# Graph network, five layers: histogram tables stored in pairs, a reordered layer boundary, and 14 extra matmuls after each layer's sums

**Profiler page.** One profiled execution on the slowest core, in us unless ns is written; L12 is line 12 of the kernel. 1 busy time (PEld: TensorE's weight loads), 2 busy tenths in 40 slices (PEclk: granted clock), 3 DMA queues, 4 the chain that ended last, 5 costly groups with the idle time before them and its releaser, 6 DMA issues.

```text
span 1176.4 us, 17922 instructions
## 1 busy us (share of the span) xinstructions
PE 1043.6 (89%) x6780; PEld 604.2 (51%) x6780; DVE 495.4 (42%) x843; ACT 271.6 (23%) x569; POOL 112.4 (10%) x85
## 2 busy tenths in 40 slices
PE   4978865557999997999997999997999997999995
PEld 4977854444644444644444644444644444644444
DVE  6577897976321125521125521125521216511115
ACT  4400077876200013300013300013300003300002
POOL 4005067670000000000000000000000000000000
PEclk9999987997999998999998999998999998999997
DMA  7815020001000000000000000000000000000006
GB/s 273 358 24 43 21 30 9 10 1 45 1 9 18 9 9 11 18 15 11 9 9 10 18 16 10 9 9 10 18 18 9 9 9 10 0 18 9 9 9 219
DMA packets 38331, 39.81 MB, mean 34 GB/s; under 512 B 19541, under 2 KB 32753, under 8 KB 37408
## 3 DMA queue, kind: packets, MB, share of 16 engines
q1 hardware_dynamic: 37584, 37.18, 10.1%
q0 software_dynamic: 720, 2.29, 1.2%
HBM read 34.63 MB, written 4.84 MB: 34 GB/s over the span
## 4 chain that ended last, share of the span: by engine, by line
PE 70%; DVE 3%; DMA 1%; ACT 1%; issue 1%; DVEq 0%
PE bank L1306 46%; PE bank L1293 9%; PE bank L1275 8%; PE bank L1318 7%; DMA work<-dst_factor_dram 1%; DVE countsT L1166 1%; DVE work L1099 0%; DVE work L1059 0%; PE bank L1256 0%; ACT hs L1180 0%; ACT hT L1187 0%; DVE hT L1158 0%; DVE stats L1109 0%; DVE small L1139 0%; ACT hT L1216 0%
## 5 line engine op out<-in xcount | busy, mean ns | idle before, releaser
L1306 PE MATMUL bank<-countsT,hs 128*128 (+1 forms) x3000 | 559.1, 348 | 0.0
L1306 PEld LDWEIGHTS bank<-countsT,hs 128*128 128x128 f16 x3000 | 259.5, 98 | 295.0
L1099 DVE TENSOR_TENSOR work<-bank,work 128x512 f32<-128x512 f32 (+1 forms) x70 | 43.6, 623 | 466.9 <-PE bank L1306 448.7
L1216 ACT ACTIVATE hT<-work,small 128x512 f32 (+2 forms) x70 | 46.8, 668 | 610.3 <-DVE work L1104 610.3
L1275 PE MATMUL bank<-work,hT 128*128 128x256 f16 (+1 forms) x750 | 108.0, 286 | 29.0 <-DVE hT L1069 29.0
L1293 PE MATMUL bank<-countsT,hs 128*128 128x512 f16 x500 | 127.4, 380 | 0.0
L1275 PEld LDWEIGHTS bank<-work,hT 128*128 128x128 f16 (+1 forms) x750 | 75.6, 102 | 68.5 <-DVE hT L1069 32.5
L800 PE MATMUL bank<-hT 128*128 128x125 f16 x625 | 51.7, 243 | 45.2 <-DVE hT L737 31.1
L1045 DVE SCALAR_TENSOR_TENSOR hs<-bank,dcol,hs 128x256 f16<-128x256 f32 (+1 forms) x125 | 59.9, 482 | 69.2 <-ACT hs L1206 67.6
L1318 PE MATMUL bank<-hT,work 128*128 (+2 forms) x420 | 84.3, 352 | 0.0
L866 ACT CAST countsT<-bank 128x500 f16<-128x500 f32 (+1 forms) x157 | 78.6, 597 | 20.1 <-PE bank L800 19.9
(11 more groups left out here) (166 smaller groups left out, 576.8 us busy)
## 6 DMA issues: line engine op xcount, KB each, us to landing
countsT<-src_lane_dram SPq DMA_DIRECT2D x7, 1920.0 KB, 19.8
work<-dst_factor_dram SPq DMA_DIRECT2D x30, 256.0 KB, 3.2
hs<-in_x SPq DMA_DIRECT2D x1, 3072.0 KB
work<-in_L_gnn_mlp_w SPq DMA_DIRECT2D x5, 512.0 KB, 3.9
countsT<-in_x SPq DMA_DIRECT2D x4, 640.0 KB, 6.6
out<-countsT SPq DMA_DIRECT2D x4, 640.0 KB
edge_weight<-hT SPq DMA_DIRECT2D x7, 120.0 KB, 1.7
hT<-in_edge_attr SPq DMA_DIRECT2D x1, 826.9 KB
```

Source lines behind the costliest of these rows:

```text
L1216: nc.scalar.activation(hT3[:, h, bass.ds(c * CH, width(c))], summed[:, h, 0:width(c)], ACT.Relu, bias=bias_now[:, h:h + 1]).then_inc(s_rel ...
L1306: last = nc.tensor.matmul(banks[h][:, 0:w], hs4[:, i, s, h * P:(h + 1) * P], countsT[:, bass.ds(c * CH + i * NP, w)], start=(i == 0 and s ...
```

**Starting point.**

| what | us |
| --- | --- |
| median of 3 runs | 1174.79 (1174.31 to 1176.73) |
| the profiled execution, its own time | 1178.15 |
| its span in the trace | 1176.4 |
| TensorE matmul busy (PE) | 1043.6, 89% of the span |
| VectorE busy (DVE) | 495.4, 42% |
| ScalarE busy (ACT) | 271.6, 23% |
| share of the chain that ended last: PE | 70% |
| sums over the counts (L1306), 3000 matmuls | 559.1 |
| 100 of them, 512 columns each, in the chain of waits | 21.58 |
| lookup matmuls (L598), 128x128 weights, 25 columns, 840 | 58.7 |
| count-matrix matmuls (L800), 128x128 weights, 125 columns, 625 | 51.7 |

**Reference program.**

```python
h = relu(layernorm(x))
deg = segment_sum(ones, dst)                 # the histogram of dst
dinv = deg ** -0.5
norm = dinv[src] * dinv[dst]
for l in range(5):
    edge_fea = concat([attr[:, 3:] @ ew1[l], attr[:, 0:3] @ ew2[l]])
    agg = segment_sum(norm[:, None] * (h[src] + edge_fea), dst)
    h = relu(concat([h, agg], 1) @ mlp_w[l] + mlp_b[l])
    mu, var = h.mean(0), h.var(0)
    h = (h - mu) * rsqrt(var + 1e-5) * bn_g[l] + bn_b[l]
    if l != 4: h = relu(h)
out = x + h
```

**Modification.** The histogram's one-hot tables are stored as pairs of edges: for each pair and digit, two neighbouring elements. The tail's destination factors are loaded once into a tile of their own. The batch statistics' chain is rearranged: the first aggregate runs before the second half's statistics, ScalarE's square root reads the variances with epsilon as its bias, and the sequence for scale and shift has one link less. The copy of the bias moves behind the first feature pieces. A message runs its high-half matmuls as soon as the high half is there (`s_hhi`) and the low-half ones when that is (`s_norm`). `own(0)` runs after the first three messages instead of after all sums of chunk 0. After the last sums of each layer, 14 matmuls of 512 columns write a bank that the next message overwrites.

```diff
-        oh_lo = early(EP, 2 * HCH * LO).rearrange("p (b v t) -> p b v t", b=2, v=LO)
-        oh_hi = early(EP + 2 * HCH * LO, 2 * HCH * HI).rearrange("p (b v t) -> p b v t", b=2, v=HI)
+        oh_lo = early(EP, 2 * HCH * LO).rearrange("p (b m v s) -> p b m v s", b=2, v=LO, s=2)
+        oh_hi = early(EP + 2 * HCH * LO, 2 * HCH * HI).rearrange("p (b m v s) -> p b m v s", b=2, v=HI, s=2)
...
                     for oh, digit, size in ((oh_lo, dst_lo, LO), (oh_hi, dst_hi, HI)):
-                        last = nc.vector.tensor_tensor(oh[:, b], digit_of[:, 0:size], digit[:, bass.ds(t0, HCH)]
-                                                       .unsqueeze(1).broadcast_to([P, size, HCH]), ALU.is_equal)
+                        own = digit[:, bass.ds(t0, HCH)].rearrange("p (m s) -> p m s", s=2)
+                        last = nc.vector.tensor_tensor(
+                            oh[:, b], digit_of[:, 0:size].unsqueeze(1).broadcast_to([P, HCH // 2, size, 2]),
+                            own.unsqueeze(2).broadcast_to([P, HCH // 2, size, 2]), ALU.is_equal)
...
-                            last = nc.tensor.matmul(banks[0][0:LO, 0:HI], oh_lo[:, b, :, t], oh_hi[:, b, :, t],
+                            last = nc.tensor.matmul(banks[0][0:LO, 0:HI], oh_lo[:, b, t // 2, :, t % 2], oh_hi[:, b, t // 2, :, t % 2],
...
                 weights_in(0)
+                sp.dma_start(tail_factor[:, :], dst_factor_dram[LAST * CH:LAST * CH + TAIL_CH].partition_broadcast(P)).then_inc(s_tf, 16)
+                sp.wait_ge(s_tf, 16)
...
-                    factors_in(l * NCH + LAST, LAST)
...
-                    dve.wait_ge(s_hhi, (l - 1) * NPC + q + 1)
+                    dve.wait_ge(s_hhi, l * NPC + q + 1)
...
-                    nc.vector.tensor_copy(bias_now, aff[:, 0, bass.ds(l * HALVES, HALVES)])
                     if not first:
                         low_features(l, 0)
                         low_features(l, 1)
                         affine(l, 2)
+                    nc.vector.tensor_copy(bias_now, aff[:, 0, bass.ds(l * HALVES, HALVES)])
...
-                        if h == 0:
-                            dve.wait_ge(s_df, 16 * n + 16)
-                        nc.vector.tensor_tensor(summed[:, h, 0:w], banks[h][:, 0:w], dst_factor[:, 0:w],
+                        if w < CH:
+                            factor = tail_factor[:, 0:w]
+                            dve.wait_ge(s_tf, 16)
+                        else:
+                            factor = dst_factor[:, 0:w]
+                            if h == 0:
+                                dve.wait_ge(s_df, (l * LAST + c) * 16 + 16)
+                        nc.vector.tensor_tensor(summed[:, h, 0:w], banks[h][:, 0:w], factor,
...
-                    chunk_stats(n0 + LAST, LAST, 0, TAIL)
+                    chain(chunk_stats(n0 + LAST, LAST, 0, TAIL))
+                    nc.vector.memset(bn_shift, 0.0)
+                    nc.vector.bn_aggr(bn_mv[:, 0], stats4[:, 0].rearrange("p c s -> p (c s)"))
                     chain(chunk_stats(n0 + LAST, LAST, 1, TAIL))
-                    nc.vector.memset(bn_shift, 0.0)
-                    for f in range(HALVES):
-                        last = nc.vector.bn_aggr(bn_mv[:, f], stats4[:, f].rearrange("p c s -> p (c s)"))
-                    chain(last)
-                    nc.vector.tensor_scalar(bn_v, bn_mv[:, :, 1], EPS, None, ALU.add).then_inc(s_bnvar, 1)
+                    nc.vector.memset(bn_less, 0.0)
+                    nc.vector.bn_aggr(bn_mv[:, 1], stats4[:, 1].rearrange("p c s -> p (c s)")).then_inc(s_bnvar, 1)
                     dve.wait_ge(s_bnvar, l + 1)
+                    nc.vector.tensor_scalar(bn_v, bn_mv[:, :, 1], EPS, None, ALU.add)
+                    chain(nc.vector.tensor_scalar(bn_less, bn_mv[:, :, 0], -1.0, None, ALU.mult))
                     dve.wait_ge(s_bnroot, l + 1)
                     cols = bass.ds(l * HALVES, HALVES)
-                    newton(bn_v, bn_r, bn_t, aff[:, 1, cols], bn_scale, chain)
-                    chain(nc.vector.scalar_tensor_tensor(bn_t, bn_mv[:, :, 0], -1.0, bn_scale, ALU.mult, ALU.mult))
-                    chain(nc.vector.tensor_tensor(bn_shift, bn_t, aff[:, 2, cols], ALU.add))
+                    chain(nc.vector.reciprocal(bn_r, bn_r))
+                    nc.vector.tensor_tensor(bn_gain, bn_r, aff[:, 1, cols], ALU.mult)
+                    chain(nc.vector.scalar_tensor_tensor(bn_t, bn_r, -0.5, bn_v, ALU.mult, ALU.mult))
+                    chain(nc.vector.tensor_tensor(bn_t, bn_t, bn_r, ALU.mult))
+                    chain(nc.vector.scalar_tensor_tensor(bn_scale, bn_t, 1.5, bn_gain, ALU.add, ALU.mult))
+                    for f in range(HALVES):
+                        last = nc.vector.scalar_tensor_tensor(bn_shift[:, f:f + 1], bn_scale[:, f:f + 1], bn_less[:, f:f + 1],
+                                                              aff[:, 2, bass.ds(l * HALVES + f, 1)], ALU.mult, ALU.add)
+                    chain(last)
...
-                    nc.scalar.activation(bn_r, bn_v, ACT.Sqrt).then_inc(s_bnroot, 1)
+                    nc.scalar.activation(bn_r, bn_mv[:, :, 1], ACT.Sqrt, bias=eps_now[:, :]).then_inc(s_bnroot, 1)
...
-                    if block_piece(i) is not None:
-                        pe.wait_ge(s_norm, l * NPC + block_piece(i) + 1)
-                    for f in range(HALVES):
-                        for s, ws in PASSES:
+                    for s in range(2):
+                        if piece is not None:
+                            pe.wait_ge((s_hhi, s_norm)[s], l * NPC + piece + 1)
+                        for f in range(HALVES):
+                            for ws in range(2 - s):
...
                     for i in range(MB):
                         message(l, i)
+                    own(0)
                     for i in range(BLOCKS):
...
-                    n0 = l * NCH
-                    own(0)
                     own(LAST)
...
                     sums(n0 + LAST, LAST, 0)
                     sums(n0 + LAST, LAST, 1)
+
+                    for i in range(BUSY):
+                        nc.tensor.matmul(banks[5][:, 0:CH], hs4[:, 0, 0, 0:P], hs[:, 2 * D:2 * D + CH], start=True, stop=True)
```

More of the change, by code:

```diff
@@ L56, in gnn_program @@
     MB = 3
+    BUSY = 14
     TB = 4
@@ L77, in gnn_program @@
     assert NP >= N and NP % GCH == 0 and TAIL_CH <= LO and EP >= E + CAP and BLOCKS * P >= N and D == 2 * P
-    assert LTURNS * LDEEP * LT == EPP and LT * BLOCKS <= 512 and EPP % HCH == 0 and HSTEPS % 2 == 0
+    assert LTURNS * LDEEP * LT == EPP and LT * BLOCKS <= 512 and EPP % HCH == 0 and HCH % 2 == 0 and HSTEPS % 2 == 0
     assert PAD_DST >= NP + WIN and BLOCKS % BQ == 0 and TAIL <= LO
@@ L129, in gnn_program @@
         high_sign = sb("high_sign", [P, 1], f32)
+        tail_factor = sb("tail_factor", [P, TAIL_CH], f32)
+        eps_now = sb("eps_now", [P, 1], f32)
         sum_scale = sb("sum_scale", [P, 1], f32)
@@ L139, in gnn_program @@
         lane_bc3 = lane_bc.rearrange("p (m t) -> p m t", t=TURN_EDGES)
-        oh_lo = early(EP, 2 * HCH * LO).rearrange("p (b v t) -> p b v t", b=2, v=LO)
-        oh_hi = early(EP + 2 * HCH * LO, 2 * HCH * HI).rearrange("p (b v t) -> p b v t", b=2, v=HI)
+        oh_lo = early(EP, 2 * HCH * LO).rearrange("p (b m v s) -> p b m v s", b=2, v=LO, s=2)
+        oh_hi = early(EP + 2 * HCH * LO, 2 * HCH * HI).rearrange("p (b m v s) -> p b m v s", b=2, v=HI, s=2)
         o = EP + 2 * HCH * (LO + HI)
-        digit_of = early(o, HCH * LO).rearrange("p (v t) -> p v t", v=LO)
-        o += HCH * LO
+        digit_of = early(o, 2 * LO).rearrange("p (v s) -> p v s", s=2)
+        o += 2 * LO
         block_of = early(o, BLOCKS * LT).rearrange("p (a t) -> p a t", a=BLOCKS)
@@ L283, in _ @@
                 nc.gpsimd.memset(zeros16[:, :], 0.0)
-                nc.gpsimd.iota(digit_of, [[1, LO], [0, HCH]], base=0, channel_multiplier=0,
+                nc.gpsimd.iota(digit_of, [[1, LO], [0, 2]], base=0, channel_multiplier=0,
                                allow_small_or_imprecise_dtypes=True).then_inc(s_digits, 1)
@@ L900, in gnn_program @@
         s_scaled = [sem("s_scaled0"), sem("s_scaled1")]
-        s_df, s_own, s_comb, s_relu = (sem(n) for n in ("s_df", "s_own", "s_comb", "s_relu"))
+        s_df, s_tf, s_own, s_comb, s_relu = (sem(n) for n in ("s_df", "s_tf", "s_own", "s_comb", "s_relu"))
         s_bnvar, s_bnroot, s_affine = sem("s_bnvar"), sem("s_bnroot"), sem("s_affine")
@@ L910, in gnn_program @@
         bias_now = small[:, 14:16]
+        bn_less, bn_gain = small[:, 16:18], small[:, 18:20]
         x_again = countsT[:, 0:2 * BLOCKS * D].bitcast(f32).rearrange("p (i f) -> p i f", i=BLOCKS)
@@ L1032, in _ @@
                 link(nc.vector.memset(parts(1, LAST, TAIL, TAIL_CH - TAIL), 0.0))
+                dve.sem_inc(s_hhi, NPC)
                 dve.sem_inc(s_norm, NPC)
                 dve.wait_ge(s_lnz, BLOCKS)
+                nc.vector.memset(eps_now[:, :], EPS)
```

(27 more changed lines are left out.)

**Predicted.** The prediction took TensorE to bound both places the change touches, the histogram and the layer boundaries. Its sum was 1174.8 - 20 (histogram) - 20 (boundaries) - 3 (ends) = about 1132 us, range 1123 to 1144.

**Effect.** The kernel now needs 3.0% less time.

| | before | changed |
| --- | --- | --- |
| median of the runs beside each other | 1175.76 us (4 runs) | 1141.07 us (4 runs, 1136.48 to 1144.45) |
| ratio | | 0.9703, interval 0.9664 to 0.9742 |
| the profiled execution, time / span | 1178.15 / 1176.4 us | 1136.48 / 1134.8 us |
| first message of layer 0 starts (trace) | 286.00 us | 256.29 us |
| sum of the four gaps, last sums to next first message | 33.7 us | 21.7 us |

The forecast was 1132 us, range 1123 to 1144. The profiled execution of the changed kernel is its fastest; experiment 2 shows that about 8 us of the 29.7 us that its trace gains ahead of layer 0 are a matter of the single execution.

What follows compares the result with a forecast made beforehand.

Steps and rivals of the forecast that it cites:

- The histogram: Histogram stage: with operand stride 2 instead of 42, TensorE falls to about VectorE's pace, saving 19 to 23 us, taken as 20.
- The gap between layers: Each layer boundary: preloaded tail 1.7 us, shorter statistics chain 0.8, message 0 starting on its high half 0.8; together 3.3 us.
- The clock: First messages after each boundary: added matmuls hold 2.4 GHz, saving 2.3 us, less 0.6 for late edge weights and missing features.
- The ends: Start of the first layer and end of the last: 3 us saved in all.
- 20 for the boundaries: Four boundaries between layers: 5 us saved at each by the shorter gap and the held clock, 20 us in all.
- The strongest way to the other side: Histogram comparisons at half rate cost 5 us, edge weights held back 1 us a layer: 1183 us; slower given 0.02.

Runs made afterwards that it cites:

- experiment 2: The changed kernel run once more with no edit, as a second trace of the same program: 1143.76 us median of 4, ratio 0.9698.
- experiment 6: Kernel before with the histogram part alone, plus 34 added matmuls of 448 columns behind each layer's edge weights: 1161.33 us, one run, beside 1181.24.
- experiments 4 and 5: Kernel before with one table in pairs: in 4 only the weights' (low digits), 1179.46 us; in 5 only the moving one (high digits), 1184.04 us.
- experiments 1, 2, 3 and 6: 1: kernel before with the histogram part alone, 1157.33 us; 3: changed kernel without the 14 added matmuls, 1146.71 us; 2 and 6 have their own lines.

**Why the prediction was right, and which of its terms were not.**

The changed kernel took 1141.07 us against 1175.76, ratio 0.9703; the forecast was 1132 us with a range of 1123 to 1144, so the time lies near the slow end of the range (1143.76 in a second measurement). **The main cause is the histogram's operand layout:** with the histogram part alone the kernel took 1157.33 us against 1178.4, 21.1 us less, of the 34.6 us that the whole change gave on the same chip. The shorter gaps between the layers gave nearly all the rest; that is read from the traces, as no run had the new boundaries alone.

- **The histogram: forecast 20 us, measured 21.1 by the medians; in the traces the lookups behind it start 22.3 us sooner.** The forecast read that TensorE's matmuls at 121 ns set the pace, and that with a stride of 2 elements instead of 42 VectorE's comparisons would. So it came: 58 ns a matmul, a step of 42 every 2.7 us, of which TensorE works 2.44. With only the weights' table in pairs the pace was 107 ns, with only the moving one 120 ns: the two costs do not add up, the slower operand sets the pace, and one alone buys little. The first started the lookups 4.1 us sooner, the second not at all (0.4 us later), and neither single run was faster than its partner (1179.46 against 1178.4 us, 1184.04 against 1181.24). Why a stride costs what it does no run shows: measured are a stride of 84 bytes and one of 4, at 121 and 58 ns, and none between.
- **Not in the forecast: 2.4 us earlier start, and 5 us given back.** GpSimd fills 128 columns of digits instead of 2688, and VectorE's first comparison starts at 11.58 us instead of 14.00. In all, TensorE's histogram ends 27.1 us earlier, yet the lookups start only 22.3 us earlier, because VectorE's work behind its last comparison (8.7 us up to its read of the sums at 47.00) used to run while TensorE was still summing and now lies open: that read came 1.4 us after the last sum and now comes 6.2 us after it. A step that was hidden behind the slow engine became the path. In the waits of the changed kernel (38 to 95 us: who <- for whom, total, times, longest) it is the first row; the second is VectorE, which met the edge attributes still on their way, while TensorE's first lookups already ran:

```profile
PE bank L586 <- DVE hT L454: 6.4, 1, 6.4
DVE countsT L485 <- DMA hT<-in_edge_attr: 4.4, 1, 4.4
```

- **The gap between layers: forecast 3.3 us a boundary, measured 3.0.** Of 8.4 us are left 5.4. At the second boundary, the one read in detail, it is 3.2 us: the last combine comes 1.9 us sooner after the last sums (forecast 1.7), the chain behind it is 0.4 us shorter (forecast 0.8), and the first message starts 0.9 us sooner after the scale and shift (forecast 0.8). The four gaps sum to 21.7 us from 33.7.
- **The clock: the step that missed. Forecast 2.3 us a boundary less 0.6, measured 0.0 to 0.4.** The clock did hold, at three boundaries of four. But the forecast took the cost of the low clock from the worst boundary (5.8 us against 3.5; layer 0 does the same matmuls in 3.1 us at a clock of 1.00, 286.00 to 289.08 in the trace of before), and took the low clock as the only limit. That filling the idle time would hold the clock was its estimate too: before the first messages of the second boundary TensorE was idle 7.57 us in the kernel before, 4.36 without the added matmuls and 0.98 in experiment 6, and the clock over the first 18 matmuls behind it was 0.50, 0.50 and 1.00; in the changed kernel, with 1.15 to 1.34 us idle there, it held at three boundaries of four. With the clock held in the old layout of the boundary, the stretch of a layer fell only from 167.3 us to 166.4 (the kernel before, with the same boundaries, has 166.8); in the changed kernel it is 166.3 to 166.5 where the clock held, and 168.1 behind the second boundary, where it did not: 1.6 us for the fall there. Layer 0, whose features are ready, takes 165.1 in the same trace. (The mean of layers 1 to 4 is 166.8 us in both traces of the changed kernel, 166.8 in that of before and 167.3 in that of the histogram part alone.) Of the 1.3 us between, 0.7 are waits of the first messages for feature halves that VectorE makes (0.29 and 0.38), 0.3 in layers 1 to 3 a wait of the sums for VectorE, and the trace does not show the rest as idle. In the kernel before TensorE had no idle time in these stretches (167.57 of 167.57 us busy behind the second boundary): the slow clock had covered the waits, of which 0.49 and 0.59 us show in experiment 6, where it held. Without the 14 matmuls the kernel took 1146.71 us against 1143.76, with intervals that overlap a little, and the traces put 2.4 us of that on the boundaries. The node's own product, moved forward, can fill only what is idle behind those messages (0.6 us in the trace with the old boundaries and the clock held), not the waits between them; that is read from the traces and was not tested by itself.
- **The ends: also a miss. Forecast 3 us at the start of the first layer and the end of the last, measured 0.3.** From the last matmul of the count-matrix part to the first message it is 24.7 us before and 24.3 and 25.6 in the two traces of the changed kernel, so the start gave nothing that shows. At the end, the first transposes of the output start 2.1 us sooner after the last sums, but transfers bind it: 6.4 MB of x and output. The stretches of before and changed, in this order (busy us of TensorE, its weight loads, VectorE, ScalarE, GpSimd, clock, DMA share, GB/s):

```profile
1160.00:1168.00 8.00, 7.25 (x40) 6.39 (x39) 7.90 (x23) 1.98 (x4) 0.00 (x0) 0.65 0.98 322
1168.00:1176.40 8.40, 0.77 (x5) 0.32 (x4) 1.54 (x5) 0.00 (x0) 0.00 (x0) 0.76 0.60 196
```

```profile
1118.70:1126.70 8.00, 5.75 (x35) 3.39 (x34) 6.60 (x20) 0.00 (x0) 0.00 (x0) 0.99 1.09 371
1126.70:1134.80 8.10, 0.00 (x0) 0.00 (x0) 0.00 (x0) 0.00 (x0) 0.00 (x0) 0.50 0.44 151
```

In the last 8 us no engine of the changed kernel works; it waits for its last stores (151 GB/s over that stretch, after 371 in the one before), and the time from the last sums to the end is 24.4 us against 24.7.

The forecast's sum was 43 us: 20 for the histogram, 20 for the boundaries, 3 for the ends. Measured were 34.6, of which 21.1 for the histogram and 13.6 for the rest, by the traces 11 to 12 of it for the gaps and what is left for clock and ends. The sum missed by 8 to 9 us, 5 to 7 for the clock and 3 for the ends, and only the width of the range took that in. The strongest way to the other side (comparisons at half rate, and edge weights held back by 1 us a layer; its terms add up to 1184 us, not 1183) did not come: the comparisons kept their pace, and the edge weights cost 0.1 to 0.3 us at two of the boundaries.

What stays open: why the clock falls at the second boundary and not at the others, in both traces of the changed kernel, with the same idle times before it (1.34 and 0.29 us there, 1.32 and 0.29 at the third). No run varied it. Open as well is which of the changes at the boundary gave how much of the 3.0 us: they ran only together.

**What to carry to other kernels.**

Where matmuls are short (here 64 weight columns and 49 moving ones), look at the stride of both operands in SBUF and change both: 121 ns went to 58 here, and to 107 or 120 with one alone. When an engine waits, price a fix of its clock or its speed by a stage where nothing else is waited for (here layer 0), not by the gap to the ideal: what stood hidden behind the slow engine comes next. And where a faster stage ends, look at what the next engine has still to do before it reads the result, since that work turns from hidden to open.

**What the runs showed of the hardware.**

- A strided operand slows TensorE, and the slower of the two sets the pace: 49 moving columns at a stride of 84 bytes held the pace at 107 ns, 64 weight columns at 120 ns; at a stride of 4 bytes both together took 58 ns.
- A large fill by GpSimd held up VectorE. Timeline of before, then of changed:

```profile
3.30 3.55 POOL L284 IOTA countsT<- 128x2688 f16 x1
...
4.62 2.58 DVE L386 TENSOR_SCALAR countsT<-countsT 128x420 int32<-128x420 int32 x1 [2.80 <-DMA countsT<-in_src]
```

```profile
3.30 0.84 POOL L288 IOTA countsT<- 128x128 f16 x1
...
4.60 0.53 DVE L390 TENSOR_SCALAR countsT<-countsT 128x420 int32<-128x420 int32 x1 [2.78 <-DMA countsT<-in_src]
```

  The same operation of VectorE took 2.58 us beside the fill and 0.53 us without it. It ended 0.35 us after the fill did. In experiments 4 and 5, where a fill of the same size ran from 4.12 to 7.67 us, it took 3.38 and 3.35 us and ended 0.34 us after it; in the other traces with the short fill alone (experiments 1, 2, 3 and 6) it took 0.58 to 0.75 us. By what the fill holds it up is not shown.
- Two small operations of GpSimd can hold up the whole chain, by chance. Two executions of the changed kernel differed by 8.4 us ahead of the layers and by 0.2 us from there to the end. 4.6 of the 8.4 lie in the count-matrix stage, where in six of eight traces two operations of GpSimd on 8x320 elements took 7.5 to 7.8 and 7.1 us beside VectorE's comparisons, ScalarE waited 8.3 to 8.4 us for GpSimd, and TensorE 7.0 us for ScalarE. In the other two traces they took at most 2.4 us. A comparison of two single traces would have put that on the change. What decides between the two is not shown.
